# Channel mix with channels on partitions, run per query slice inside the last key block

**Profile.** How to read it: one execution, slowest core, us unless ns; L and a number is a source line. 1 busy time by engine, 2 the same in 40 slices (tenths; PEclk the granted TensorE clock), 3 DMA queues, 4 the chain that set the end, 5 groups by cost and what they waited for, 6 DMA issues and landing times.

```text
span 1264.8 us, 23249 instructions; the slowest of 8 cores (1250.8 to 1264.8 us)
## 1 busy us (share of the span) xinstructions
PE 1046.9 (83%) x7530; PEld 702.0 (56%) x7530; DVE 870.5 (69%) x917; ACT 902.7 (71%) x1190; POOL 59.4 (5%) x97
## 2 busy tenths in 40 slices
PE   3897788889997998998788998977777646998998
PEld 2353355555555666666566666655566534565554
DVE  5310576455579887788987777798799956665663
ACT  2555566677778899888889888899899824455442
POOL 2002000000000000000000000000000010000000
PEclk9899899899999999999999999999999968999999
DMA  9846238411136355538865623449565370334401
GB/s 284 271 38 58 60 76 159 74 54 46 45 95 150 75 122 74 112 66 161 138 110 69 116 46 60 75 65 261 74 147 113 68 155 1 104 118 147 132 36 68
DMA packets 110981, 130.38 MB, mean 103 GB/s; under 512 B 80304, under 2 KB 93760, under 8 KB 109904
## 3 DMA queue, kind: packets, MB, share of 16 engines
q1 hardware_dynamic: 106560, 97.36, 34.3%
q0 software_dynamic: 4304, 31.52, 13.3%
HBM read 82.64 MB, written 52.50 MB: 107 GB/s over the span
## 4 chain that ended last, share of the span: by engine, by line
PE 49%; ACT 18%; DVE 13%; issue 10%; DMA 6%; SPq 2%; ACTq 1%; DVEq 0%; POOL 0%; POOLq 0%
PE ps L320 13%; ACT eg L609 11%; PE ps L313 8%; PE ps L395 8%; PE ps L413 7%; PE ps L490 4%; DMA qd<-qst 2%; PE ps L479 2%; DVE eg L887 2%; PE ps L468 2%; DMA xt<-x 2%; DVE xr L974 2%; DMA qsl<-qd 2%; DVE xk L967 2%; SPq L1148 2%
## 5 line engine op out<-in xcount | busy, mean ns | idle before, releaser
L609 ACT ACTIVATE eg<-ps 128x912 bf16<-128x912 f32 x576 | 515.1, 931 | 22.7 <-PE ps L395 15.8
L395 PE MATMUL ps<-qsl,kT 128*128 128x228 bf16 x2304 | 322.6, 264 | 97.6 <-ACT eg L609 67.1
L413 PE MATMUL ps<-eg,vN 128*128 128x228 bf16 x2304 | 311.5, 266 | 3.3 <-DVE cxo L896 2.7
L395 PEld LDWEIGHTS ps<-qsl,kT 128*128 128x128 bf16 x2304 | 201.3, 98 | 192.6 <-issue 160.0
L887 DVE TENSOR_TENSOR eg<-eg,rr 128x3648 bf16<-128x3648 bf16 x144 | 295.4, 2052 | 6.8 <-ACT rr L620 6.8
L870 DVE TENSOR_TENSOR d<-eg 128x1824 bf16<-128x1824 bf16 x144 | 159.1, 1105 | 137.0 <-ACT eg L609 137.0
L413 PEld LDWEIGHTS ps<-eg,vN 128*128 128x128 bf16 x2304 | 228.4, 99 | 12.3 <-issue 4.1
L320 PE MATMUL ps<-xnT,wk 128*128 128x512 bf16 x512 | 119.3, 389 | 20.2 <-ACT eg L609 13.2
L313 PE MATMUL ps<-wv,xnT 128*128 128x512 bf16 x512 | 123.4, 385 | 0.0
L320 PEld LDWEIGHTS ps<-xnT,wk 128*128 128x128 bf16 x512 | 49.3, 100 | 84.0 <-issue 32.3
L880 DVE TENSOR_TENSOR den<-d 128x912 f32<-128x912 bf16 x72 | 79.8, 1109 | 13.0 <-DVE d L875 12.8
(11 more groups left out here) (100 smaller groups left out, 839.5 us busy)
## 6 DMA issues: line engine op xcount, KB each, us to landing
ctxd<-cxo POOLq DMA_DIRECT2D x27, 912.0 KB, 7.3
qsl<-qd SPq DMA_DIRECT2D x34, 456.0 KB, 8.0
xt<-x SPq DMA_DIRECT2D x24, 512.0 KB, 5.5
x<-x SPq DMA_DIRECT2D x17, 512.0 KB, 6.3
ctxd<-cxo SPq DMA_DIRECT2D x9, 912.0 KB, 5.1
out<-x SPq DMA_DIRECT2D x16, 512.0 KB, 2.8
cxi<-ctxd SPq DMA_DIRECT2D x9, 512.0 KB
xs<-x SPq DMA_DIRECT2D x8, 512.0 KB, 13.1
```

Of the source, the lines that this page charges most:

```text
L395: r = e.matmul(ps[:, o:o + W], kT[blk % 2][:, g * 1024 + kk * 128:g * 1024 + kk * 128 + 128], qsl[:, (s % 2) * GW + g * W:(s % 2) * GW + ( ...
L413: r = e.matmul(ps[:, o:o + W], vN[blk % 2][:, kk * D + g * 128:kk * D + g * 128 + 128], src[:, (m % 2) * GW + g * W:(m % 2) * GW + (g + 1) ...
L609: e.activation(eg[(n // 2) % RING][:, o:o + 4 * W], psap((u % 2) * 1024, [[512, 2], [1, 2 * W]]), AF.Exp, scale=1.0 / 32.0).then_inc(s_dr, 1)
```

**Timings so far.**

| | us |
|---|---|
| median of 3 runs | 1268.46 |
| profiled execution, its own time | 1266.34 |
| its span (core 1) | 1264.8 |
| busy in the span: TensorE, VectorE, ScalarE, GpSimd | 1046.9, 870.5, 902.7, 59.4 |
| busy in 930 to 990 us (steps without projections): the same four | 46.65, 54.80, 57.39, 2.59 of 60 |
| busy in 990 to 1050 us (end of the steps, start of the channel mix): the same four | 32.14, 44.73, 25.68, 5.83 of 60 |
| busy in 1120 to 1265 us (channel mix): the same four | 128.70, 85.29, 63.47, 6.31 of 145 |

**Task.**

```python
x = hidden_states                              # (4, 4096, 1024), float32
x = x + attention(layernorm(x))                # 8 heads of 128
x = x + ffn(layernorm(x))

def attention(h):
    q, k, v = (h @ W + b for each of q, k, v)  # each (b, n, 8, 128)
    scores = einsum('bngh,bmgh->bnmg', q, k) / sqrt(1024)
    probs = softmax(scores, axis=-1)           # over the 8 heads g, not over the keys
    return einsum('bnmg,bmgh->bngh', probs, v)

def ffn(x):
    x_prev = x shifted down by one token
    r = sigmoid((mu_r*x + (1-mu_r)*x_prev) @ W_r)
    k = square(relu((mu_k*x + (1-mu_k)*x_prev) @ W_k))
    return r * (k @ W_v)
```

**Modification.** The channel mix is done by query slices of 228 instead of tiles of 128 tokens, and begins as soon as a slice has its last key block. Channels stay on partitions, as attention leaves them, so all transposes are gone. The host hands over x also in that layout (`xres`) and turns the output back. GpSimd's queue copies `xres` into `ctxd` at the start, and each segment of the first three key blocks adds to it there. In the last block VectorE adds PSUM to the slice loaded from `ctxd`, which gives x1 of the slice. Sums over channels are made by additions on GpSimd (for the last slice on VectorE) and a matmul with ones. The six half products of a slice (K, R, V, two each, 32 matmuls of 228 columns) go through the same two PSUM buffers as the scores, at fixed steps after the slice's end (9, 11, 13, 13, 15, 16; other offsets for the last slice). GpSimd subtracts the mean and multiplies by the gate; x1 is stored to the output, and the gated product is added to it in memory. ScalarE now takes Sigmoid between the exponentials.

```diff
+F0 = (NBLK - 1) * NSL
+LASTN = NIT + 23
+    first = [KPB * (F0 + f) + 16 for f in range(NSL - 1)] + [KPB * (SEGS - 1) + 12]
+    for f, n0 in enumerate(first):
+        steps = (4, 9, 11, 13, 13, 15, 16) if f < NSL - 1 else (4, 13, 14, 15, 15, 17, 18)
+        for key, o in zip(("ST", "FK0", "FK1", "FR0", "FR1", "FV0", "FV1"), steps):
+            mix_after.setdefault(n0 + o, []).append((key, f))
     # TensorE
+        def sums(f):
+            b = begin(("ST", f))
+            e.wait_ge(s_rh, f + 1)              # last slice: s_tv
+            e.matmul(bank(b, 2 * W), ones[:], srhs[:], start=True, stop=True).then_inc(s_fill, 1)
+        def product(key, f, w, xin, h):
+            b = begin((key, f))
+            for q in range(4):
+                o = (b + q // 2) * 512 + (q % 2) * W
+                for cj in range(8):
+                    r = e.matmul(ps[:, o:o + W], w[:, cj * D + (4 * h + q) * 128:...],
+                                 xin[:, cj * W:(cj + 1) * W], start=(cj == 0), stop=(cj == 7))
+            r.then_inc(s_fill, 1)
     # ScalarE
+            def square_x1(f):                   # at n0 + 1
+                e.activation(xsq[:], x1[f % 2][:], AF.Square).then_inc(s_xq, 1)
+            def rstd_mix(f):                    # at n0 + 5: Ln, then Exp, of 228 each
+            def mix_drain(key, f):
+                b, h = drain_of((key, f)), int(key[2])
+                if key[1] == "K":
+                    e.activation(kact[:, part], src, AF.Relu).then_inc(s_dr, 1)
+                    e.activation(kact[:, part], kact[:, part], AF.Square).then_inc(s_sq, 1)
+                elif key[1] == "R":
+                    e.activation(rsg[:, part], src, AF.Sigmoid).then_inc(s_dr, 1)
+                else:
+                    e.wait_ge(d_oa[h], 16 * f)
+                    e.activation(tmul[h][:], src, AF.Copy).then_inc(s_dr, 1)
     # VectorE
+            def add_x1(f):                      # at n0: two halves of 912, PSUM + SBUF
+            def variance(f):                    # at n0 + 5: two of 228
+            def normed(f):                      # at n0 + 7
+                e.tensor_tensor(xnm[1:], x1[f % 2], rstd broadcast, op=OP.mult)
+                e.tensor_tensor(diff, xnm[1:], xnm[0:W], op=OP.subtract).then_inc(s_df, 1)
+            def mix_k(f):                       # at n0 + 9, mix_r at n0 + 11
+                for g in range(8):
+                    r = e.scalar_tensor_tensor(xk[:, g * W:(g + 1) * W], diff[...], cvec[...], xnm[...])
     # GpSimd
+        for f in range(NSL):
+            e.dma_start(ctxd.ap()[:, f * GW:(f + 1) * GW], xres_h.ap()[:, f * GW:(f + 1) * GW]).then_inc(d_in, 16)
+        for s in range(F0):
+            add_ctx(s)
+        def trees(f):                           # x1: 912, 456, 228 elements; its squares: the same
+            e.tensor_tensor(stmp[:], x[:, 0:4 * W], x[:, 4 * W:8 * W], op=OP.add).then_inc(s_tp, 1)
+            ...
+        def centre(f):
+            e.wait_ge(s_dr, use["ST", f] + 1)
+            e.tensor_tensor(x, x, ap(stc, 0, [[0, 8], [1, W]]), op=OP.subtract).then_inc(s_xc, 1)
+        def gate(f, h):
+            e.wait_ge(s_dr, use["FV%d" % h, f] + 1)
+            e.tensor_tensor(tmul[h][:], tmul[h][:], rsg[:, h * 4 * W:(h + 1) * 4 * W], op=OP.mult)
+        def add_out(f, h):
+            e.dma_start(out_h.ap()[...], tmul[h][:], accum_op=OP.add).then_inc(d_oa[h], 16)
+        for f in range(NSL):
+            if f < NSL - 1:
+                trees(f)
+                centre(f)
+            if f:
+                for h in range(2):
+                    gate(f - 1, h)
+                    add_out(f - 1, h)
-    channel_mix() on TensorE, ScalarE and VectorE, load_tile and store_out on the queue of SyncE
```

More of the change, by code:

```diff
@@ L156, in build_nc @@
     wvT = at("wvTs", 8 * D, BF16, KV0)
[L157 to L169, removed]
+    x1 = [at("x1_%d" % i, GW, F32, XNT0 + 7296 * i) for i in range(2)]
+    xsq = at("xsq", GW, F32, XNT0 + 14592)
+    xnm = at("xnm", NH * (W + 1), BF16, XNT0 + 21888)
+    srhs = at("srhs", 2 * W, F32, XNT0 + 25568)
+    t0o, t1o = XNT0 + 27392, KV0 + 16384 + 10944
+    assert t0o + 3648 <= A0
+    tmul = [at("tmul%d" % i, 4 * W, F32, o) for i, o in enumerate((t0o, t1o))]
+    diff = at("diff", GW, BF16, KV0 + 16384)
+    xk = at("xk", GW, BF16, KV0 + 16384 + 3648)
+    kact = at("kact", GW, BF16, KV0 + 16384 + 7296)
+    stmp = at("stmp", 4 * W, F32, CXO0)
+    rsg = at("rsg", GW, BF16, CXO0)
+    stc = at("stc", 2 * W, F32, CXO0 + 3648)
+    smv = at("smv", 2 * W, F32, CXO0 + 5472)
+    tmp8 = at("tmp8", 4 * W, F32, D10)
     ps = nc.alloc_psum_tensor("ps", [128, 4096], F32)
@@ L199, in build_nc @@
     d_ql = [sem("d_ql%d" % i) for i in range(2)]
-    d_cx, d_ca = sem("d_cx"), sem("d_ca")
+    d_ca = sem("d_ca")
     d_wf = [sem("d_wf%d" % i) for i in range(3)]
     d_fl = [sem("d_fl%d" % i) for i in range(3)]
-    d_ci = [sem("d_ci%d" % i) for i in range(3)]
-    d_xl = [sem("d_xl%d" % i) for i in range(7)]
-    d_out = [sem("d_out%d" % i) for i in range(6)]
+    d_in = sem("d_in")
+    d_xa = [sem("d_xa%d" % i) for i in range(2)]
+    d_o1 = [sem("d_o1_%d" % i) for i in range(2)]
+    d_oa = [sem("d_oa%d" % i) for i in range(2)]
     s_one, s_bn, s_mv, s_ve, s_rs = sem("ones"), sem("bn"), sem("mv"), sem("veps"), sem("rstd")
@@ L227, in build_nc @@
     after = unit_plan()
+    first = [KPB * (F0 + f) + 16 for f in range(NSL - 1)] + [KPB * (SEGS - 1) + 12]
+    mix_after = {}
+    for f, n0 in enumerate(first):
+        steps = (4, 9, 11, 13, 13, 15, 16) if f < NSL - 1 else (4, 13, 14, 15, 15, 17, 18)
+        for key, o in zip(("ST", "FK0", "FK1", "FR0", "FR1", "FV0", "FV1"), steps):
+            mix_after.setdefault(n0 + o, []).append((key, f))
     stream = list(start)
-    for n in range(NIT):
-        stream += [("S", n, 0), ("S", n, 1)] + ([after[n]] if n in after else [])
+    for n in range(LASTN):
+        if n < NIT:
+            stream += [("S", n, 0), ("S", n, 1)] + ([after[n]] if n in after else [])
+        stream += mix_after.get(n, [])
     use = {key: u for u, key in enumerate(stream)}
@@ L241, in build_nc, with ctx_free @@
             stats_at[p], root_at[p + 1], norm_at[p + 2] = [4 * c + 2 * half], [4 * c + 2 * half], [4 * c + 2 * half]
[L243 to L271, removed]
+    def ctx_free(e, s, hf):
+        if s > F0:
+            e.wait_ge(s_x1, 2 * (s - 1 - F0) + 1 + hf)
+        elif s:
+            e.wait_ge((s_ea, s_ed)[hf], s)
     def pe_program(e):
@@ L405, in ctx @@
                 e.wait_ge(s_dr, use["V", 2 * blk + kk // 4, kk % 4] + 1)
[L406 to L410, removed]
+            if kk == 0:
+                ctx_free(e, s, hf)
             for g in range(hf * 4, hf * 4 + 4):
@@ L416, in ctx, with mix @@
             r.then_inc(s_cx, 1)
-        for n in range(NIT):
-            m = n - LAG
-            if m >= 0 and m % KPB == KPB - 1:
+        def sums(f):
[3 more added lines that the diff above has]
+            else:
+                e.wait_ge(s_tv, 6)
+            e.matmul(bank(b, 2 * W), ones[:], srhs[:], start=True, stop=True).then_inc(s_fill, 1)
[4 more added lines that the diff above has]
+                for cj in range(8):
+                    r = e.matmul(ps[:, o:o + W], w[:, cj * D + (4 * h + q) * 128:cj * D + (4 * h + q) * 128 + 128],
+                                 xin[:, cj * W:(cj + 1) * W], start=(cj == 0), stop=(cj == 7))
+            r.then_inc(s_fill, 1)
+        def mix(key, f):
+            if key == "ST":
+                sums(f)
+            elif key in ("FK0", "FK1"):
+                if f == 0:
+                    e.wait_ge(d_fl[0], 16)
+                e.wait_ge(s_mk, f + 1)
+                product(key, f, wkT, xk, int(key[2]))
+            elif key in ("FR0", "FR1"):
+                if f == 0:
+                    e.wait_ge(d_fl[1], 16)
+                e.wait_ge(s_mr, f + 1)
+                product(key, f, wrT, diff, int(key[2]))
+            else:
+                if f == 0:
+                    e.wait_ge(d_fl[2], 16)
+                e.wait_ge(s_sq, 2 * f + 2)
+                product(key, f, wvT, kact, int(key[2]))
+        late = {NIT: range(278, 282), NIT + 1: (282, 283), NIT + 2: (284, 285), NIT + 3: (286, 287)}
+        for n in range(LASTN):
+            m = n - LAG
+            if n >= NIT:
+                for mm in late.get(n, ()):
+                    ctx(mm, 0)
+                    ctx(mm, 1)
+            elif m >= 0 and m % KPB == KPB - 1:
                 ctx(m, 0)
@@ L438, in pe_program @@
                 pair(*after[n])
[L440 to L520, removed]
+            for key, f in mix_after.get(n, []):
+                mix(key, f)
@@ L636, in roots @@
                 e.activation(rstd[:, t % 4:t % 4 + 2], veps[:, 0:2], AF.Exp, scale=-0.5).then_inc(s_ra, 1)
-            for n in range(NIT + 1):
-                m, b, j = n - LAG, n // 4, n % 4
-                if n >= NIT:
-                    if n == NIT:
-                        evacuate(SEGS - 2)
```

(300 more changed lines are left out.)

197 lines of the change are left out of this document (44 added, 153 removed).

**Outcome.** Change in run time: +9.9%.

The changed kernel takes 1391.84 us (median of 4 runs, 1388.96 to 1403.27) against 1269.2 us for the kernel before: ratio 1.0985, 95% interval 1.0914 to 1.1056. It is 123 us slower; 41 us faster was forecast. The profiled core spans 1390.9 us. The page's first part (busy us, share, instructions) shows that TensorE and ScalarE work as long as before (1046.9 and 902.7 us): nothing of their work was saved, and the 126 us by which this span is longer are waiting of these two.

The account below looks back on a forecast made before the run. The prediction took ScalarE to bound the last key block's steps and TensorE and engine handovers the tail: 1006 us plus 141 for about 5.9 slices made 1147, plus 80 of tail 1227 us, range 1180 to 1268.

Parts of the forecast that it names:

- ScalarE bounds the steps at 2.47 us: Last key block: two exponentials, a quarter of a Ln and an Exp, an eighth of an eviction make about 2.47 us a step.
- exponentials, Ln and table loads cost what the trace of before shows: ScalarE, last key block: exponentials 0.93 us, Ln and Exp 0.97 us each, table loads 1.28 us.
- a half product takes 3.2 us: TensorE, channel mix: priced from products of 64 matmuls of 256 columns at 6.99 us; a half product has 32 of 228.
- 1006: Last key block: 110 exponentials after 870 us are 55 steps, so the steps end near 1006 us.
- The 20 us of TensorE a slice: Channel mix: a slice's 192 matmuls of 228 columns need about 20 us of TensorE, which can only be hidden.
- a slice lengthens the steps by 12 + 12 = 24 us: Last key block: ScalarE's added work, about 12 us, plus its waits of about 2 us in each of six products.
- VectorE's 12 us: Channel mix: VectorE gets some 12 us a slice, 7 of them for 16 mixes of 0.45 us.
- the strongest way to the other side: GpSimd's unpriced sums and centring release in-order TensorE late: near 1286 us; slower by over 1% had 0.11 overall.
- the 10 us that were allowed: GpSimd case: a slice taking 10 us more through it would put the time near 1286 us.
- 870 us is step 233: Start of the count for the last key block: 870 us is step 233, with 55 steps left to step 288.
- The tail was forecast at 80 us: After the steps: 3.1 slices of 20 us and about 18 us of remaining context, last slice's start-up, gate and addition.
- 1147 was forecast: End of the steps at step 288: 1006 us plus 141 us for about 5.9 slices passed.

**Why the prediction was wrong.**

Forecast were 1227 us, 41 below the kernel before; measured were 1391.84, 123 above it. The main cause lies in the last key block. Each slice's channel mix takes its turn there in about 58 us, because TensorE stands still for VectorE's mixes: they are issued in the very step that consumes them, and GpSimd's elementwise work holds VectorE's instructions meanwhile. With GpSimd's operations cut to 8 columns and the mixes moved two steps ahead, 1391.84 us became 1287.89 us. The second cause is the copy of x into the accumulator in device memory at the start: without it alone the kernel took 1355.02 us, 37 us less. Without all three it took 1244.78 us, 25 us below the kernel before (ratio 0.9809, 0.9792 to 0.9827).

- That ScalarE bounds the steps at 2.47 us, that exponentials, Ln and table loads cost what the trace of before shows, and that a half product takes 3.2 us all held. The last exponential of the kernel before starts at 1003.8 us, where 1006 was worked out for the end of its steps. The 20 us of TensorE a slice are 18.7 by the forecast's own rows, and six half products at 3.19 us make 19.1.
- The step that failed is "a slice lengthens the steps by 12 + 12 = 24 us". It added ScalarE's work (12) and ScalarE's waits for products (2 us in each of six, 12), and listed VectorE's 12 us as if they ran aside. Eight steps of 2.47 us and 24 are 44 us a slice; it was 58. The term that was too small is the waits: in two slices ScalarE was busy 30.2 us each, near the 32 that the forecast gives it, but stood still for 28 instead of 12. TensorE waited 13.7 us a slice for the mixes for K, and ScalarE behind it. With GpSimd's operations narrow and the mixes earlier a slice took 42 us, 30.2 of work and 12.2 of waits, so the term was right for what it counted.
- Of those 13.7 us about half is position, half holding. With GpSimd's operations cut to 8 columns the wait was still 6.7 us: VectorE first adds the next slice (2.1 us), scales (2.1) and then mixes (3.0), while TensorE, which works in order, can do nothing else. The rest is holding: eight mixes took 9.6 us beside six GpSimd additions and 3.0 without them.
- Neither repair alone is worth the whole. GpSimd's operations cut to 8 columns gave 1340.78 us (51 less), the mixes two steps earlier 1350.35 us (41 less): there the additions held the mixes for R instead (9.59 us), and the subtraction held the softmax sums (2884 ns instead of 1109), for which ScalarE waited 48.9 us in 320.
- The wrong way was seen at the right engine. The forecast named GpSimd as the strongest way to the other side, by results that come late to TensorE; TensorE waited for its sums just 6.6 us in 380. GpSimd cost time by what it did to VectorE, and 58 us a slice instead of 44 is more than the 10 us that were allowed.
- That 870 us is step 233 was read in the trace of before and carried over unchanged. By 870 us the changed kernel had made 435 exponentials, the one before 468, which is 16 steps or, at 2.47 us each, about 40 us. Nine copies of 912 KB had filled the DMA engines while the first x tiles were wanted: two loads of these took 38.4 us to land where the median before was 6.8, and between 140 and 200 us, while TensorE waited, the granted clock was 0.74 (0.97 before). Without the copy 469 exponentials were made by 870 us. This traffic was in the diff, and the forecast had no term for it.
- The tail was forecast at 80 us behind the steps. It was 111.5 us in the change (last exponential at 1279.4 us, end at 1390.9), and 97.8 us without the three causes (1154.1 to 1251.9). In that profile, 25 us above 1227, the tail is 18 of the 25. In the change the steps ended at 1280 us where 1147 was forecast; these 133 us, the late start and the long slices together, and 31 of tail are nearly the whole miss of 165.

Two places of the Trainium skill bear on the cause. Its page "SBUF — State Buffer" (section "Who interferes with whom") says that a VectorE instruction with two SBUF inputs contends with a GpSimd instruction that reads SBUF, and that one with a single SBUF input, outside certain fast modes, doesn't. The trace agrees: the variance product, with both inputs in SBUF, started 0.27 us after GpSimd's subtraction of 4.27 us and took 4.25 us instead of 0.39, while the addition whose other input is PSUM kept its 1.10 us beside the gate. Its "GPSIMD Engine Reference" (section "3.1 Elementwise — side-by-side cycle accounting") gives 4497 ns for 2048 float32 elements added on GpSimd, by which 1824 would be an estimated 4.0 us; the trace has 4.25 for the subtraction of 1824.

What stays open: the narrow operations take away GpSimd's own time as well as the holding, and only the short wait for its sums speaks for the holding being what counted. Whether the early copy would cost as much if it were spread over the first block is open too, as is why the tail takes 98 us and not 80 with the three causes gone.

**What to carry to other kernels.**

When work is put between the instructions of engines that run in order, price the consumer's wait for the producer at its position in both queues, not each engine's sum of busy time; a producer issued in the step that consumes it is a wait even when its engine has room. Work moved to GpSimd wasn't free for VectorE here: give it a time in which VectorE's other input is PSUM or VectorE waits anyway, or count both. And a bulk copy at the start is paid by whatever the start is waiting for.

**What was not expected of the hardware.**

- Short VectorE instructions beside a row of GpSimd instructions were let through one for each of them. Of the eight mixes that took 9.6 us from 1122.38 us on, six ended about 0.25 us behind one of GpSimd's six additions each, and the last two took 0.44 us. The longest single mix of the run took 2.36 us, the median 0.66; beside GpSimd operations of 8 columns eight took 3.0.
- A table load took 1.283 us and the next activation followed within 0.02 us of it; ScalarE showed no longer pause in front of it either, 12 loads in 400 us with 0.2 us idle before them in all.
- After its wait for the mixes TensorE needed 4.6 to 6.1 us for 32 matmuls that take 3.19 us otherwise, so a wait of 13.7 us cost 1.4 to 3 us more behind it. TensorE did nothing between 1120 and 1132 us, and the granted clock of the matmuls that followed (1132.2 to 1135 us) was 0.50 of full, the lower of its two levels, 1.2 GHz of 2.4; for 32 that took 3.3 us (1143.3 to 1146.6 us) it was 1.00. The mean granted clock of the last block's stretches was 0.81 to 0.90, and 0.99 to 1.00 between 930 and 1115 us without the three causes.
